# The last attention layer of a four-layer graph network: its product on GpSimd replaced by a per-partition scale on ScalarE and a two-tensor maximum on VectorE

### Which function is being tuned?

```python
def _L3_gnn_ref(input, adj, W, a):
    h = jnp.matmul(input, W)                      # 1024 x 256 per graph
    f1 = jnp.einsum('bnf,f->bn', h, a[:Fout, 0])
    f2 = jnp.einsum('bnf,f->bn', h, a[Fout:, 0])
    e = jax.nn.leaky_relu(f1[:, :, None] + f2[:, None, :], negative_slope=0.2)
    logits = jnp.where(adj > 0, e, -9e15)
    attention = jax.nn.softmax(logits, axis=1)
    return jax.nn.elu(jnp.matmul(attention, h))

h = jnp.maximum(_layernorm(x, axis=-1), 0.0)
x = x + _L3_gnn_ref(h, adj, W, a)
```

### Which lines change?

GpSimd's product in the last layer is taken out; GpSimd keeps only the reciprocal roots of the next graph's normalisation. The shift that bounds the steep row becomes the full maximum and its scale 1, so that `zbuf[:, 0]` is the exponential of the whole row and `zbuf[:, 1]` that of 0.2 times the row. ScalarE writes `zbuf[:, 1] * k3[j]` into `pbuf` for each tile, VectorE takes the maximum of `zbuf[:, 0] * b3[j]` and that tile in one scalar_tensor_tensor, and then multiplies by the adjacency in the summing instruction. The copy of the values from PSUM and their scale become one ScalarE instruction for each tile, behind VectorE's reciprocal. ScalarE's casts and normalisations of the next graph are spread among its tiles.

```diff
@@ -246,7 +246,7 @@
                  "share_psum", "share_copied", "step_ready", "m_ready", "m_used", "head_psum", "head_read",
                  "hout_ready", "shift0_ready", "shift3_ready", "shift4_ready", "z4_ready", "gamma_done", "y_ready", "y_exp", "x_less_one",
                  "a3_psum", "f3_cols", "wh3_psum", "f3_ready", "a3_ready", "e3_ready", "b3_ready",
-                 "wh3_copied", "mu_ready", "pu_ready", "g3_ready", "out3_psum", "o_exp",
+                 "flat_ready", "max_ready", "pu_ready", "rden3_ready", "g3_ready", "out3_psum", "o_exp",
                  "x_done0", "x_done1", "x_done2", "x_done3", "dve_steps"]
         names += [f"adj_in{t}" for t in range(NT)] + [f"{of}_pairs{h}" for of in ("query", "key") for h in range(H)]
         names += [f"s1_in{h}" for h in range(H)]
@@ -481,15 +481,7 @@
                     nc.gpsimd.tensor_tensor(x[:, :, :], x[:, :, :], ones_b[:, :].unsqueeze(1).to_broadcast([P, NT, D]),
                                             ALU.subtract).then_inc(S["x_less_one"], 1)
 
-                    pool.wait_ge(S["a3_ready"], 1)
-                    for j in range(NT):
-                        if j >= 3:
-                            pool.wait_ge(S["pu_ready"], j - 2)
-                        nc.gpsimd.tensor_tensor(pbuf[:, j % 3, :], zbuf[:, 1, :], adjT[:, j, :], ALU.mult)\
-                            .then_inc(S["mu_ready"], 1)
-                        if j >= 3 and j % 2 == 1:
-                            norm_root(pool, 0, j // 2 - 1)
-                    norm_root(pool, 0, NT // 2 - 1)
+                    norm_roots(pool, 0)
 
                 @block.scalar
                 def _(act):
@@ -629,20 +621,34 @@
                     act.wait_ge(S["f3_ready"], 1)
                     nc.scalar.activation(zbuf[:, 1, :], pair[0][:, :], ACT.Exp, bias=f3[:, 2:3], scale=SLOPE)\
                         .then_inc(S["a3_ready"], 1)
-                    nc.scalar.activation(zbuf[:, 0, :], pair[0][:, :], ACT.Exp, bias=f3[:, 1:2], scale=STEEP)\
+                    nc.scalar.activation(zbuf[:, 0, :], pair[0][:, :], ACT.Exp, bias=f3[:, 1:2])\
                         .then_inc(S["a3_ready"], 1)
                     act.wait_ge(S["e3_ready"], 1)
                     nc.scalar.activation(b3[:, :], e3[:, 1, :], ACT.Exp, scale=STEEP).then_inc(S["b3_ready"], 1)
                     nc.scalar.activation(k3[:, :], e3[:, 2, :], ACT.Exp, scale=-STEEP).then_inc(S["b3_ready"], 1)
-                    for k in range(NT // 2):
-                        act.wait_ge(S["wh3_psum"], k + 1)
-                        nc.scalar.activation(V[:, 2 * k:2 * k + 2, :].rearrange("p t d -> p (t d)"), bank[4 + k], ACT.Copy)\
-                            .then_inc(S["wh3_copied"], 1)
-                        cast_adjacency(act, k)
-                    for t in range(NT // 2, NT):
-                        cast_adjacency(act, t)
-                    for k in range(NT // 2):
-                        normalise(act, 0, k, x_next)
+                    def flat(j):
+
+                        if j >= 3:
+                            act.wait_ge(S["max_ready"], j - 2)
+                        else:
+                            act.wait_ge(S["a3_ready"], 2)
+                            act.wait_ge(S["b3_ready"], 2)
+                        nc.scalar.activation(pbuf[:, j % 3, :], zbuf[:, 1, :], ACT.Copy, scale=k3[:, j:j + 1])\
+                            .then_inc(S["flat_ready"], 1)
+
+                    for j in range(3):
+                        flat(j)
+                    for j in range(NT):
+                        act.wait_ge(S["wh3_psum"], j // 2 + 1)
+                        act.wait_ge(S["rden3_ready"], j + 1)
+                        nc.scalar.activation(V[:, j, :], bank[4 + j // 2][:, (j % 2) * D:(j % 2 + 1) * D], ACT.Copy,
+                                             scale=rden3[:, j:j + 1]).then_inc(S["g3_ready"], 1)
+                        if j + 3 < NT:
+                            flat(j + 3)
+                        cast_adjacency(act, j)
+                        if j >= 3 and j % 2 == 1:
+                            normalise(act, 0, j // 2 - 1, x_next)
+                    normalise(act, 0, NT // 2 - 1, x_next)
                     for k in range(NT // 2):
                         act.wait_ge(S["out3_psum"], k + 1)
                         nc.scalar.activation(zbuf[:, k // 2, (k % 2) * 512:(k % 2 + 1) * 512], bank[k], ACT.Exp)\
@@ -1227,7 +1233,7 @@
                     steps.after(n)
                     n = steps.did(nc.vector.reduce_max(f3[:, 0:1], f3[:, 3:3 + NH], AX.X))
                     steps.after(n)
-                    n = steps.did(nc.vector.tensor_scalar(f3[:, 1:2], f3[:, 0:1], -STEEP, None, ALU.mult))
+                    n = steps.did(nc.vector.tensor_scalar(f3[:, 1:2], f3[:, 0:1], -1.0, None, ALU.mult))
                     nc.vector.tensor_scalar(f3[:, 2:3], f3[:, 0:1], -SLOPE, None, ALU.mult).then_inc(S["f3_ready"], 1)
                     dve.wait_ge(S["f3_cols"], 1)
                     n = steps.did(nc.vector.tensor_scalar(e3[:, 0, :], bank[2][:, 0:NT], f3[:, 0:1], None, ALU.add))
@@ -1238,19 +1244,15 @@
                     dve.wait_ge(S["b3_ready"], 2)
                     for j in range(NT):
 
-                        n = steps.did(nc.vector.tensor_scalar(PU[:, j, :], zbuf[:, 0, :], b3[:, j:j + 1], k3[:, j:j + 1],
-                                                              ALU.mult, ALU.max))
-                        steps.after(n)
-                        dve.wait_ge(S["mu_ready"], j + 1)
-                        nc.vector.tensor_tensor_reduce(out=PU[:, j, :], in0=PU[:, j, :], in1=pbuf[:, j % 3, :], scale=1.0,
+                        dve.wait_ge(S["flat_ready"], j + 1)
+                        nc.vector.scalar_tensor_tensor(PU[:, j, :], zbuf[:, 0, :], b3[:, j:j + 1], pbuf[:, j % 3, :],
+                                                       ALU.mult, ALU.max).then_inc(S["max_ready"], 1)
+                        dve.wait_ge(S["max_ready"], j + 1)
+                        nc.vector.tensor_tensor_reduce(out=PU[:, j, :], in0=PU[:, j, :], in1=adjT[:, j, :], scale=1.0,
                                                        scalar=0.0, op0=ALU.mult, op1=ALU.add,
                                                        accum_out=den3[:, j:j + 1]).then_inc(S["pu_ready"], 1)
                         dve.wait_ge(S["pu_ready"], j + 1)
-                        n = steps.did(nc.vector.reciprocal(rden3[:, j:j + 1], den3[:, j:j + 1]))
-                        steps.after(n)
-                        dve.wait_ge(S["wh3_copied"], j // 2 + 1)
-                        nc.vector.tensor_scalar(V[:, j, :], V[:, j, :], rden3[:, j:j + 1], None, ALU.mult)\
-                            .then_inc(S["g3_ready"], 1)
+                        nc.vector.reciprocal(rden3[:, j:j + 1], den3[:, j:j + 1]).then_inc(S["rden3_ready"], 1)
 
                         if j >= 1:
                             make_mask(dve, j - 1)
```

### What does the profiler show before the change?

The page is one execution under the profiler, slowest core; times in us unless marked ns, Lnnn a source line. Parts: engine busy times, 40 slices in busy tenths (PEclk is TensorE's granted clock), DMA queues, the critical chain, the costliest instruction groups (busy, mean ns, idle before and its releaser), DMA issues. The chain is left out here.

```text
span 6166.7 us, 142188 instructions
## 1 busy us (share of the span) xinstructions
PE 5132.4 (83%) x58200; PEld 3860.9 (63%) x58200; DVE 4930.6 (80%) x9718; ACT 3642.0 (59%) x5821; POOL 982.7 (16%) x639
## 2 busy tenths in 40 slices
PE   7969799697996969879698796987969879698796
PEld 4747567475675756757567575665756757566575
DVE  7778787787877888778887788877788777887778
ACT  5647656465664656646566465664657546575565
POOL 0020210202002030020300203002020020200202
PEclk9989899898998989989899898998989999899998
DMA  2010110201102011020110201102011110111101
GB/s 82 29 60 12 63 36 29 65 7 63 36 29 68 3 63 36 29 69 2 63 36 29 69 2 63 36 32 66 2 63 36 39 60 14 51 36 56 43 29 42
DMA packets 127245, 253.71 MB, mean 41 GB/s; under 512 B 23232, under 2 KB 59712, under 8 KB 126528
## 3 DMA queue, kind: packets, MB, share of 16 engines
q1 hardware_dynamic: 124688, 242.83, 12.2%
q10 hardware_dynamic: 1840, 0.96, 0.1%
HBM read 159.29 MB, written 17.30 MB: 29 GB/s over the span
## 5 line engine op out<-in xcount | busy, mean ns | idle before, releaser
L954 DVE CUSTOM_DVE_ANT_0 zbuf<-pair,maskN 128x1024 f32<-128x1024 f32 x1024 | 1250.3, 1222 | 83.1 <-PE pair L684 64.3
L516 ACT ACTIVATE pbuf<-zbuf,nmax 128x1024 f32<-128x1024 f32 x1024 | 1168.7, 1141 | 127.8 <-DVE nmax L954 127.8
L695 PE MATMUL pair<-identF,pbuf 128*128 128x128 f32 x8192 | 1114.7, 279 | 65.5 <-DVE wide L963 65.5
L695 PEld LDWEIGHTS pair<-identF,pbuf 128*128 128x128 f32 x8192 | 878.5, 141 | 302.9 <-issue 185.5
L329 POOL TENSOR_TENSOR rstd<-vareps,nhalf 128x2 f32<-128x2 f32 x324 | 281.7, 870 | 4712.7 <-DVE vareps L305 4712.7
L525 ACT ACTIVATE wide<-pair 128x512 f32<-128x512 f32 x1024 | 610.9, 597 | 408.8 <-PE pair L695 377.7
L601 ACT ACTIVATE zbuf<-headpairs,theta 128x1024 bf16<-128x1024 f32 x768 | 823.9, 1147 | 19.2 <-DVE wide L1131 17.5
L963 DVE COPY wide<-pair 128x512 f32<-128x512 f32 x1024 | 706.8, 690 | 126.6 <-PE pair L695 108.0
L852 PE MATMUL pair<-adjN,wide 128*128 128x66 f16 x8192 | 567.4, 197 | 201.6 <-DVE wide L1131 172.4
L852 PEld LDWEIGHTS pair<-adjN,wide 128*128 128x128 f16 x8192 | 533.5, 100 | 234.4 <-issue 107.4
L712 PE MATMUL pair<-wide,V 128*32 128x128 f32 x16384 | 643.1, 278 | 0.7
(11 more groups left out here) (155 smaller groups left out, 8697.0 us busy)
## 6 DMA issues: line engine op xcount, KB each, us to landing
headpairs<-in_adj SPq DMA_DIRECT2D x136, 512.0 KB, 9.8
headpairs<-qkparts SPq DMA_DIRECT2D x1024, 64.0 KB, 2.0
headpairs<-s_rows SPq DMA_DIRECT2D x128, 512.0 KB, 7.5
qkparts<-in_x SPq DMA_DIRECT2D x17, 1024.0 KB, 5.7
out<-x SPq DMA_DIRECT2D x64, 256.0 KB, 2.1
w<-in_L_gnn_W SPq DMA_DIRECT2D x2, 256.0 KB, 8.8
s_rows<-qkparts SPq DMA_DIRECT2D x16, 32.0 KB
wq<-in_L_gnn_Wq SPq DMA_DIRECT2D x1, 256.0 KB, 4.8
```

What stands on the lines that cost most here:

```text
L516: nc.scalar.activation(pbuf[:, u % 3, :], zbuf[:, u % 3, :], ACT.Exp, bias=nmax[:, u:u + 1], scale=-1.0, accum_out=den[:, HG * g + r:HG * ...
L695: last = nc.tensor.transpose(bank[4 + half][:, q * P:(q + 1) * P], pbuf[:, u % 3, j * P:(j + 1) * P], identF[:, :])
L954: nc.vector.tensor_tensor_reduce(out=zbuf[:, u % 3, :], in0=pair[u % 2][:, :], in1=maskN[:, it, :], scale=-1.0, scalar=3e38, op0=ALU.add, ...
```

### How fast was the old version?

| | |
|---|---|
| time, median of 3 runs | 6165.1 us (6164.58 to 6169.23) |
| the profiled execution: its own time, its span | 6168.47 us, 6166.7 us |
| busy share of the span: TensorE, VectorE, ScalarE, GpSimd | 83%, 80%, 59%, 16% |
| granted TensorE clock, mean of the span | 0.938 |
| tile loop of the first graph, TensorE's products (L918) from first to last | 383.13 to 419.66 us |
| granted clock in 383 to 423 us | 1.00 |
| one pair of tiles on VectorE, start of the maximum (L1241) of tile 2 to that of tile 4 | 388.77 to 399.27 us, 10.50 us |
| scale of the values (L1252) and mask (L294) when they ran at 397.53 and 397.80 us | 0.35 and 0.42 us |
| VectorE's last residual of the graph (L1273) ends, first work of the next pass | 425.07 us, 427.55 us |

### What happened to the run time?

Faster: a run takes 2.6% less time than it did.

With the change the kernel takes 6006.5 us (median; 6002.25 to 6017.02) against 6166.7 us (6164.58 to 6169.23): a ratio of 0.9743, 95% interval [0.9726, 0.976]. The profiled execution took 6002.25 us, its span is 6000.3 us against 6166.7, at a granted clock of 0.936 against 0.938.

The account below looks back on a forecast made before the run. VectorE held TensorE up in the tile loop; afterwards a pair at 7.3 us would just match TensorE. Ending 9.5 us earlier a graph, about 150 over 16, gives 6165 - 150 = 6015 us; range up to 6065, lower end not given.

Parts of the forecast that it names:

- TensorE waits for VectorE, and some 3.5 us of a pair's 10.5 are collision: Tile loop: VectorE takes 10.50 us a pair; GpSimd's multiplying slows its scale and mask, 3.5 us a pair.
- The two-tensor maximum at 1.22 us: VectorE in the tile loop: a maximum reading two f32 tensors takes 1.22 us instead of 0.81.
- a pair at 10.5 - 3.5 - 0.55 (two scales) + 0.85 (two maxima) = 7.3: VectorE's pair of tiles: collision and two scales go, dearer maxima come; about 7.3 us instead of 10.5.
- ScalarE keeps up: ScalarE in the tile loop: flat rows, scales, casts and normalisations come to some 6.5 us a pair.
- VectorE's pair takes just what TensorE needs for two tiles: Tile loop: VectorE's pair at 7.3 us is just what TensorE needs for two tiles.
- TensorE starts where the projection ends and needs 8 x 3.6 us, to 410.2: Last layer's products: from about 381.4 us, 28.8 us for eight tiles, ending near 410.2 instead of 419.7.
- 16 graphs times 9.5 us, 6015 us: Whole kernel: 9.5 us saved a graph, about 150 us over 16 graphs, 6165 down to 6015 us.
- The way to the other side, a maximum as slow as beside GpSimd: Tile loop: maximum takes some 3 us, ScalarE's V comes late; pair near 11 us, about 6185 us; no chance given.

Follow-up runs that it names:

- the pause: Kernel before with only V's scale moved to ScalarE, plus three unread activations a graph ahead of the last layer's exponentials: 6170.3 us, ratio 1.0006 to before.

### Why was the prediction right?

The main cause: GpSimd's product of the flat row and the adjacency held VectorE up, and VectorE was what TensorE waited for. With that product left out of the old kernel and nothing else moved, the time was 6000.9 us, against 6006.5 for the whole change and 6169.3 for the old kernel measured beside it. With the product put back into the new kernel as work that nothing reads, it was 6196.3 us.

By the stretch from the last layer's first exponential to the next graph's first work, 53.6 us before, the parts add up. Leaving out the product gives -11.4 us (42.2). Making the flat rows on ScalarE and the maximum of two tensors on VectorE costs +3.7 (45.9, the new kernel with the scale of V still on VectorE). Moving that scale to ScalarE gives -3.0 (42.9). The sum is -10.7 us a graph, 171 us for 16.

Point by point:

- *TensorE waits for VectorE, and some 3.5 us of a pair's 10.5 are collision.* Right. Without the product a pair took 7.04 us. The hold-up isn't tied to an instruction. Where the scale had been moved away alone, it fell on the mask (2.15 us instead of 0.41) and on an instruction of two elements a partition (2.08 us instead of 0.15). The Trainium skill, "SBUF — State Buffer", section "Who interferes with whom", says that VectorE and GpSimd share one pair of SBUF ports as an exclusive lock, which VectorE needs for its two-port modes and, against a GpSimd instruction that reads SBUF, for any instruction with two SBUF inputs; the later one waits in full. The traces agree: the two-input maximum took 2.93 us beside a product and 1.28 alone.
- *The two-tensor maximum at 1.22 us, a pair at 10.5 - 3.5 - 0.55 (two scales) + 0.85 (two maxima) = 7.3.* Near: 1.28 and 7.18, in part because two terms were both too small and have opposite signs. The two maxima cost 0.93 us a pair, and taking away the two scales gave 0.79, since each scale also had to wait for the reciprocal's result (with the scale put back a pair took 7.97 us).
- *ScalarE keeps up.* Right: flat rows at 1.14 us, scales at 0.47 (put at 0.5), and it still waited up to 1.7 us for a reciprocal.
- *VectorE's pair takes just what TensorE needs for two tiles; TensorE starts where the projection ends and needs 8 x 3.6 us, to 410.2.* The start was right; the end was 409.27. The term of the sum that was mis-sized is the tile: 3.6 us came from halving one row of two tiles behind a wait, 7.17 us. That row contains the slower start behind the wait and the tail of its last matmul, each once. Where TensorE does not wait, its tiles start 3.45 us apart, and all eight took 28.06 us. From the end of the projection (381.38 us) it was 27.9, not 28.8. That is 0.9 of the 1.2 us by which 9.5 us a graph fell short of 10.7; the tail gave 0.3 more, from TensorE's end to the next graph's first work 7.89 us before and 7.55 after. VectorE's pair is 0.27 us longer than TensorE's two tiles, so the two are not quite even; it cost one short wait, at the seventh tile.
- *16 graphs times 9.5 us, 6015 us.* Measured 6006.5. What the forecast never considered is that the untouched rest of a graph could change. It took 5266.3 us against 5261.4, which is small here by good fortune. With the scale put back on VectorE it took 5287.0 us, and with the scale alone moved 5311.6 (in the slowest of ten executions; by the medians some 38 us more than before), enough to swallow that kernel's whole gain: its last stretches were 30 us shorter in sum, and its time was 6174.4 us against 6166.3.
- *The way to the other side, a maximum as slow as beside GpSimd.* It did not come, since no large GpSimd instruction was left beside it. With a product added to the new kernel that nothing reads it did come: 2.93 us in the first tile, a pair of 10.85 us and 6196.3 us in all.

That TensorE and no longer VectorE sets the pace was shown by leaving VectorE's eight masks out: 6005.0 us against 6006.5, with TensorE's eight tiles at 27.79 us instead of 28.06.

What stays open is which places in the rest draw the half-speed clock and whether a given change will. The traces show that it happens, not a way to foresee it.

### What carries over to other kernels?

Before work is given to GpSimd to relieve VectorE, look at what VectorE's instructions cost while it runs: here each product, 2.4 us long and itself off the critical path, cost the engine on the path some 1.7 us (3.5 us a pair). When the engine that sets the pace changes, further relief of the old one brings little: VectorE's masks left out of the new kernel made its pair 0.67 us shorter, and the stretch 0.7 us a graph. And price a change of a few tens of microseconds by the stretch that it touches in the trace, since the total can move as much by the clock alone.

### What did the runs show of the hardware?

- The rest of a graph, the same code everywhere, took from 326.1 to 333.5 us (2.3%; in two first graphs 324.4 and, the pause taken off, 324.5), following the granted clock: 0.94 or 0.91 over the same work in one execution. The clock stood at one of its two levels, 2.4 and 1.2 GHz. It fell to the lower at the end of the third layer: in the kernel before TensorE had no matmul from 1870 to 1885 us, and the granted clock was 0.59 in 1870 to 1875 and 0.50 from 1875 to 1895, when TensorE was at work again, and 1.00 from 1900 on. The Trainium skill, "TensorE: Matmul & The Clock Gate", section "What's actually happening", says that the activity monitor's window runs freely, so that where the clock changes depends on how the work falls into it. The runs fit that, though none shows the window: an added pause of 2.58 us a graph gave back, in the profiled executions, some 45 us of the rest (by the medians some 35).
- The hold-up goes both ways. GpSimd's root of two elements a partition (L329) took 0.70 us as the median of 324 in the kernel before, and 1.65 us in the loop after, where it starts 0.17 us behind a two-input maximum of 1.28 us.
- Behind a product, an instruction of two elements a partition took 1.9 us more than alone (2.08 us, not 0.15), and a mask of 1024 elements 1.7 us more (2.15, not 0.41). The shorter instruction was not held up less.
